# QKV weights loaded and split in column blocks beside the first projections, and binding scores issued in pairs

**Profiler page.** The page is one execution under the profiler, slowest core; times in us unless marked ns, Lnnn a source line. Parts: engine busy times, 40 slices in busy tenths (PEclk is TensorE's granted clock), DMA queues, the critical chain, the costliest instruction groups (busy, mean ns, idle before and its releaser), DMA issues. The chain is left out here.

```text
span 3341.8 us, 62425 instructions
## 1 busy us (share of the span) xinstructions
PE 3146.8 (94%) x24128; PEld 1707.6 (51%) x24128; DVE 2271.2 (68%) x3919; ACT 1744.6 (52%) x2123; POOL 1940.3 (58%) x2065
## 2 busy tenths in 40 slices
PE   0899999999999999999989799998999999999999
PEld 0355555555555555555544455554455665655444
DVE  8377777777777777777877687776466666652622
ACT  3277777777777777777667522222245555552000
POOL 2277777777777777777666522221466666641522
PEclk9999999999999999999999899999999999999999
DMA  4122222222222222222334654453222323223643
GB/s 189 41 62 71 65 71 68 71 65 72 68 78 64 71 71 65 73 66 65 109 111 127 197 166 158 152 165 118 97 83 102 104 106 107 103 76 126 219 155 145
DMA packets 277927, 344.11 MB, mean 103 GB/s; under 512 B 92289, under 2 KB 206977, under 8 KB 276610
## 3 DMA queue, kind: packets, MB, share of 16 engines
q1 hardware_dynamic: 272962, 323.33, 30.6%
q10 hardware_dynamic: 4608, 16.78, 1.3%
q0 software_dynamic: 64, 0.01, 0.0%
HBM read 200.95 MB, written 138.55 MB: 102 GB/s over the span
## 5 line engine op out<-in xcount | busy, mean ns | idle before, releaser
L734 DVE TENSOR_REDUCE nmax<-ring_ps 128x1 f32<-128x512 f32 x1024 | 677.4, 687 | 417.0 <-PE ring_ps L535 414.5
L858 POOL TENSOR_TENSOR elo<-e,ehi 128x1024 f16<-128x1024 f32 x256 | 670.1, 2618 | 354.5 <-ACT ehi L671 354.5
L665 ACT ACTIVATE e<-st_ps,exp_scale 128x1024 f32<-128x1024 f32 x512 | 571.3, 1116 | 368.7 <-PE st_ps L545 307.6
L584 PE MATMUL proj_ps<-xnT,arena 128*128 128x512 f16 x3072 | 748.9, 380 | 3.3 <-DVE xnT L779 2.5
L671 ACT ACTIVATE ehi<-st_ps,exp_scale 128x1024 f16<-128x1024 f32 x512 | 569.0, 1111 | 0.0
L1587 PE MATMUL f_ps<-wT,fxT 128*128 128x512 f16 x1920 | 433.9, 381 | 2.9 <-DMA fxT<-xT_scratch 2.9
L584 PEld LDWEIGHTS proj_ps<-xnT,arena 128*128 128x128 f16 x3072 | 272.0, 97 | 285.9 <-ACT stage L683 11.8
L535 PE MATMUL ring_ps<-ks,qs 96*128 96x512 f16 x1024 | 396.0, 387 | 16.9 <-DVE nmax L734 16.1
L545 PE MATMUL st_ps<-qs,ks 98*128 98x512 f16 x1024 | 392.3, 383 | 12.5 <-ACT ehi L671 11.2
L562 PEld LDWEIGHTS ctx_ps<-v_sb,ehi 128*128 128x128 f16 x4096 | 312.2, 97 | 153.1 <-DVE sums L761 37.7
L562 PE MATMUL ctx_ps<-v_sb,ehi 128*128 128x65 f16 x4096 | 371.7, 192 | 13.3 <-DVE sums L761 11.8
(11 more groups left out here) (233 smaller groups left out, 4658.6 us busy)
## 6 DMA issues: line engine op xcount, KB each, us to landing
qk_scratch<-qk_hl SPq DMA_DIRECT2D x128, 256.0 KB, 2.3
fxT<-xT_scratch SPq DMA_DIRECT2D x64, 512.0 KB, 3.5
qs<-qk_scratch SPq DMA_DIRECT2D x192, 128.0 KB, 2.7
ks<-qk_scratch SPq DMA_DIRECT2D x192, 128.0 KB, 2.9
arena<-x_scratch SPq DMA_DIRECT2D x48, 512.0 KB, 4.4
ctx_scratch<-ctx SPq DMA_DIRECT2D x64, 256.0 KB, 3.2
xb<-in_L_attn_a_x_dram SPq DMA_DIRECT2D x32, 512.0 KB, 4.3
x_scratch<-xb SPq DMA_DIRECT2D x32, 512.0 KB, 2.6
```

The lines of the kernel that those rows point to most:

```text
L584: mm = pe.matmul(proj_ps[:], wqk[:, wp, c, H * qk + P * g:H * qk + P * g + P], xnT[:, b % 2, xp, c, :], start=(n == 0), stop=(n == 23))
L665: nc.scalar.activation(e32[:, half], st_ps[:, half], ACT.Exp, scale=exp_scale[:, 0:1]).then_inc(e32_done, 1)
L734: dve.tensor_reduce(nmax[:, h % 2, c:c + 1], ring_ps[:, ring_max(h, c) % 2, :], AX.X, ALU.max, negate=True).then_inc(ring_free, 1)
L858: nc.gpsimd.tensor_tensor(elo[:, h % 2, 2:4, :], e32[:, 1], ehi[:, h % 2, 2:4, :], ALU.subtract).then_inc(elo_pool, 1)
```

**Timings so far.**

| | before |
|---|---|
| median of 3 runs | 3347.74 us (3346.71 to 3348.81) |
| profiled execution: own time, span | 3343.6 us, 3341.8 us |
| PE busy | 3146.8 us (94%) |
| DVE busy | 2271.2 us (68%) |
| ACT busy | 1744.6 us (52%) |
| POOL busy | 1940.3 us (58%) |
| mean granted PE clock | 0.989 |

**Computes.**

```python
x = x + attn_a(layernorm(x))      # qkv = x @ qkvw + qkvb, softmax, ctx @ ow + ob
x = x + ffn(layernorm(x))         # dense = x @ weight.T + bias, masked by cluster hits
x = x + attn_b(layernorm(x))      # see below
x = x + ffn(layernorm(x))
...
# attn_b
Q = xh * q_bind
K = xh * k_bind
V = xh * v_bind
scores = jnp.einsum('bthd,bshd->bhts', Q, K) * scale
attn = jnp.where(causal, jax.nn.sigmoid(scores * 4.0), 0.0)
out = jnp.einsum('bhts,bshd->bthd', attn, V)
```

**Patch.** The QKV weight is kept as six blocks of columns (QK columns of two groups of heads at a time, V in halves). Each block's raw f32 pieces are loaded into the place where the next block's f16 parts will lie (the last block's into e32 and ehi), so a block's hi pass waits for the lo passes of the block before it. The first phase and its barrier are gone: the first four tiles of x are loaded ahead of the weights, ACT instead of DVE normalises the first tiles, and maxima, splits, evictions and the statistics of x interleave in each engine's order. The first eight units alternate between two PSUM banks. The constant rows of ks are set by POOL instead of DVE, and POOL's two maxima over the partitions stand next to each other. The weight `wo` lies elsewhere in the arena. In the binding part the scores of a head come in two pairs of blocks with logits and a transpose between them, and at head 0 the first half of the feed-forward unit comes ahead of the scores.

```diff
-            wqk = part16(0, 32).rearrange("p (a c n) -> p a c n", a=2, c=C)
-            wv = part16(32, 48).rearrange("p (a c n) -> p a c n", a=2, c=C)
+            BLOCKS = (("QK", 0), ("V", 0), ("QK", 1), ("V", 1), ("QK", 2), ("QK", 3))
+            NB = len(BLOCKS)
+
+            def half_of(j, i, a):
+                return part16(8 * j + 4 * i + 2 * a, 8 * j + 4 * i + 2 * a + 2)
+
+            def wqk(g, qk, a, c):
+                return half_of(BLOCKS.index(("QK", g // 2)), qk, a)[:, 2 * P * c + P * (g % 2):2 * P * c + P * (g % 2) + P]
+
+            def wv(half, a, c):
+                return half_of(BLOCKS.index(("V", half)), c // 4, a)[:, S * (c % 4):S * (c % 4) + S]
...
+                def raw_of(j, i):
+                    if j < NB - 1:
+                        return part32(8 * (j + 1) + 4 * i, 8 * (j + 1) + 4 * i + 4)
+                    if i == 0:
+                        return e32[:].rearrange("p a h s -> p (a h s)")
+                    return ehi[:].rearrange("p a t s -> p (a t s)").bitcast(F32)
+
+                def raw_from(j, i):
+                    kind, n = BLOCKS[j]
+                    if kind == "QK":
+                        return qkvw[:, H * i + 2 * P * n:H * i + 2 * P * n + 2 * P].rearrange("(c p) n -> p c n", p=P)
+                    return qkvw[S * i:S * i + S, 2 * H + S * n:2 * H + S * n + S].rearrange("(c p) n -> p c n", p=P)
+
+                LOADS = [(j, i) for kind in ("QK", "V") for j in range(NB) if BLOCKS[j][0] == kind for i in range(2)]
+
+                def bank(u):
+                    return ring_ps[:, 1] if place[u] < len(PRO) and place[u] % 2 else proj_ps[:]
...
-                        for t in range(FIRST):
+                        for t in range(T):
+                            sp.dma_start(x_first(t), x_t[t // T, t % T]).then_inc(x0_in[t], 16)
+                        for n, (j, i) in enumerate(LOADS):
+                            piece = raw_of(j, i).rearrange("p (c n) -> p c n", c=C if BLOCKS[j][0] == "QK" else C // 2)
+                            sp.dma_start(piece, raw_from(j, i)).then_inc(qkv_in[n], 16)
+                        for t in range(T, FIRST):
+                            sp.wait_ge(x0_turned, 2 * (t - T) + 2)
...
+                                wait(pe, proj_free, place[u] - 1 if place[u] < len(PRO) else place[u])
...
+                                    pe.wait_ge(qkv_lo, 2 * BLOCKS.index(("QK", g // 2)) + 2)
...
+                        pe.wait_ge(p0_id, 2)
                         for t in range(T):
                             turn_first(t)
                         for i, u in enumerate(PRO):
                             unit(u, 0, 24)
-                            if i < 2:
-                                turn_first(T + i)
-                        pe.wait_ge(const_done, 4)
+                            if i in (4, 5):
+                                turn_first(T + i - 4)
+                        pe.wait_ge(const_done, 3)
+                        pe.wait_ge(ks_ones, 1)
                         pe.wait_ge(x0_lo, 2 * FIRST)
+                        pe.wait_ge(qkv_lo, 2 * NB)
+                        pe.wait_ge(proj_free, len(PRO))
...
+                        def weight_hi(j):
+                            v = BLOCKS[j][0] == "V"
+                            act.wait_ge(p0_sc, 6 if v else 3)
+                            for i in range(2):
+                                wait(act, qkv_lo, 2 * (j - 1) + i + 1)
+                                nc.scalar.activation(half_of(j, i, 0), raw_of(j, i), ACT.Copy, scale=sc[:, v:v + 1]).then_inc(qkv_hi, 1)
+
+                        normalise_first(0)
+                        normalise_first(1)
+                        hi_first(0)
+                        normalise_first(2)
+                        hi_first(1)
+                        normalise_first(3)
+                        hi_first(2)
+                        hi_first(3)
+                        weight_hi(0)
+                        act.wait_ge(bqk_done, 1)
+                        leave(PRO[0])
+                        weight_hi(1)
+                        leave(PRO[1])
+                        leave(PRO[2])
+                        weight_hi(2)
+                        leave(PRO[3])
+                        normalise_first(4)
+                        normalise_first(5)
+                        leave(PRO[4])
+                        hi_first(4)
+                        leave(PRO[5])
+                        weight_hi(3)
+                        hi_first(5)
+                        leave(PRO[6])
+                        weight_hi(4)
+                        leave(PRO[7])
+                        weight_hi(5)
+                        act.wait_ge(exp_ready, 1)
...
+                        def weight_max(n):
+                            kind, k = int(n >= C), n % C
+                            dve.wait_ge(qkv_in[n], 16)
+                            dve.tensor_reduce(mx[:, kind, k:k + 1], raw_of(*LOADS[n]), AX.X, ALU.max, apply_absolute_value=True).then_inc(p0_max, 1)
+
+                        def weight_scale(kind):
+                            k, done = (C, C + 2) if kind == 0 else (4, C + 8)
+                            if kind == 0:
+                                dve.wait_ge(b_in, 16)
+                            dve.tensor_reduce(mx[:, kind, k:k + 1], bias[:, 2 * C * kind:2 * C * kind + (C if kind else 2 * C)], AX.X, ALU.max,
+                                              apply_absolute_value=True).then_inc(p0_max, 1)
+                            dve.wait_ge(p0_max, done - 1)
+                            dve.tensor_reduce(m1[:, kind:kind + 1], mx[:, kind, 0:k + 1], AX.X, ALU.max).then_inc(p0_max, 1)
+                            dve.wait_ge(p0_all, kind + 1)
+                            scale_from_absmax(dve, m2[:, kind:kind + 1], es[:, kind:kind + 1], sc[:, kind:kind + 1], p0_sc, 3 * kind)
+
+                        def weight_lo(j):
+                            v = int(BLOCKS[j][0] == "V")
+                            for i in range(2):
+                                dve.wait_ge(qkv_hi, 2 * j + i + 1)
+                                dve.scalar_tensor_tensor(out=half_of(j, i, 1), in0=raw_of(j, i), scalar=sc[:, v:v + 1],
+                                                         in1=half_of(j, i, 0), op0=ALU.mult, op1=ALU.subtract).then_inc(qkv_lo, 1)
+
+                        for t in range(T):
+                            stats_first(t)
+                        for n in range(C):
+                            weight_max(n)
+                            if n < T:
+                                lo_first(n)
+                        weight_scale(0)
+                        dve.tensor_scalar(bqk[:], bias[:, 0:2 * C], sc[:, 0:1], None, ALU.mult).then_inc(bqk_done, 1)
+                        dve.scalar_tensor_tensor(out=exp_scale[:], in0=es[:, 0:1], scalar=float(HD) ** -0.5,
+                                                 in1=es[:, 0:1], op0=ALU.mult, op1=ALU.mult).then_inc(exp_ready, 1)
+                        weight_lo(0)
+                        for n in range(C, C + 4):
+                            weight_max(n)
+                        weight_scale(1)
+                        weight_lo(1)
+                        stats_first(4)
+                        stats_first(5)
+                        weight_lo(2)
+                        lo_first(4)
+                        weight_lo(3)
+                        lo_first(5)
+                        weight_lo(4)
+                        weight_lo(5)
...
+                        def weight_all(kind):
+                            pool.wait_ge(p0_max, C + 8 if kind else C + 2)
+                            nc.gpsimd.partition_all_reduce(m2[:, kind:kind + 1], m1[:, kind:kind + 1], P, RMAX).then_inc(p0_all, 1)
+
+                        with nc.allow_non_contiguous_dma(reason="a small bias, one feature per partition"):
+                            pool.dma_start(bias[:], qkvb.rearrange("(c p) -> p c", p=P)).then_inc(b_in, 16)
+                        nc.gpsimd.memset(ident[:], 0.0).then_inc(p0_id, 1)
+                        pool.wait_ge(p0_id, 1)
+                        nc.gpsimd.affine_select(out=ident[:], in_=ident[:], compare_op=ALU.not_equal, fill=1.0,
+                                                base=0, pattern=[[-1, P]], channel_multiplier=1).then_inc(p0_id, 1)
                         pool.wait_ge(const_done, 1)
-                        for t in range(FIRST):
+                        for t in range(T):
                             inv_deviation(t)
                             shift_x(t)
-                        for u in PRO:
+                        pool.wait_ge(shift_done, T)
+                        nc.gpsimd.memset(ks[3 * HD:3 * HD + 2], ONES_ROW).then_inc(ks_ones, 1)
+                        pool.wait_ge(ks_ones, 1)
+                        weight_all(0)
+                        weight_all(1)
+                        split(PRO[0])
+                        split(PRO[1])
```

(115 more changed lines are left out.)

**After the run.** The kernel now needs 1.6% less time.

The changed kernel takes 3293.1 us (median of 4 runs, 3291.52 to 3296.64) against 3347.69 us before (4 runs, 3346.71 to 3348.81). The ratio is 0.9838, 95% interval [0.9821, 0.9855].

The account below looks back on a forecast made before the run. Input transfers, DVE and ACT bound the prologue, PE's own matmuls the binding stage. 3347.74 - 46 (prologue) - 10 (binding) = 3292 us, 3278 to 3308 in 8 of 10 cases.

Parts of the forecast that it names:

- The forecast of the prologue: Prologue: x first, overlapped with the weight loads; the head loop starts near 100 instead of 145.57, minus 46 us.
- the step to 38 us: Prologue: eight QK maxima (18), statistics (6), four lo passes (5) and the transfers' start (5) bring DVE to about 38.
- The loads in 1 KB rows: Prologue, part of the strongest way to slower: with POOL's changes and ACT's order, 60 us more, 3362 us; slower 0.01.
- POOL's change from its maximum to ordinary operations: Prologue, part of the same way to slower: with 1 KB rows and ACT's order, 60 us more, 3362 us; slower 0.01.
- The binding part: Binding stage: PE idles only in front of the scores, at first heads of eight batches; net minus 10 us.
- The half unit in front: Binding stage, first heads: half an FFN unit (2.6 us) before the scores hides the 12.7 us wait for x's lo parts.
- The transposes between the pairs: Binding stage, first heads: they hide half of the scores' 6.9 us wait for the sigmoids.
- The half unit missing behind: Binding stage, behind the scores: about 0.7 us of new wait in each batch, before the weighted sum.

**Why the forecast held, and where its terms were off.**

The kernel became 54.6 us faster (3347.69 to 3293.1), and the main cause is the prologue: PE starts its projections on the first block of columns while the rest of the weights is still being split, and its head loop starts at 100.08 us instead of 145.57. With the prologue's part alone the kernel took 3307.19 us against 3348.51 on the same chip, 41.3 us less; with the binding order alone 3337.23 us, 11.3 us less.

**The forecast of the prologue (loop near 100, minus 46) was right, the step to 38 us partly by luck.** It followed DVE pass by pass: eight maxima, eight statistics passes with their aggregates and four lo passes were to end near 38, PE to start near 45, the last lo pass to end near 99. The trace has 37.5, 45.72 and 99.72. The terms given for the first of these (18 us of maxima, 6 of statistics, 5 of lo passes, 5 for the start) add up to 34 and not to 38; DVE's waits for transfers and for ACT (1.40, 1.25, 1.28 and 0.71 us), which had no term, make up the difference. The rest works because DVE and ACT do the same passes as before, at the durations that the old profile shows, and only their order against PE's changes. Most of the gain is that PE starts on the first block of columns: with the first unit held until all six blocks were split, and the rest of the new prologue kept, the loop started at 133.25 and the kernel took 3330.42 us. That start is worth 33.2 of the 45.5 us; x ahead of the weights, the missing barrier and the second bank share 12.3.

**The loads in 1 KB rows, a risk that it named, cost at most 2 us.** They are slower: a typical slice of the load moves 348 GB/s instead of 428. But at that rate a piece of 1 MB lands every 3 us, and DVE needs 2.29 for its maximum and, between the first ones, 1.28 for a lo pass of x. Among the eight maxima it waited only for the first piece (1.28 us) and the last (0.71 us).

**POOL's change from its maximum to ordinary operations, another risk that it named, was hidden.** Behind the second maximum over the partitions POOL stood 7.13 us before its next two-input operation (55.03 to 62.83), with the splits of the first two units to make. PE's units kept their step of 5.2 us. The Trainium skill, GPSIMD Engine Reference, section 2.1, puts about 6 us on the first call of a freshly loaded kernel, with no instruction of its own in the profile. This trace's gap of 7.1 us, marked "issue", is of that size; no row shows what POOL did in it, so that it is such a load is an inference.

```profile
54.80 0.35 POOL L946 PARTITION_ALL_REDUCE m<-m  x1 [16.38 <-DVE m L821]
55.03 0.67 POOL L940 CAST qk_hl<-stage 128x512 f16<-128x512 f32 x1
62.83 1.14 POOL L942 TENSOR_TENSOR qk_hl<-stage,qk_hl 128x512 f16<-128x512 f32 x1 [7.13 <-issue]
```

**The binding part: the half unit right, the pairs' gain in the wrong place.** Three terms were named. The half unit in front was to hide the 12.7 us for x's lo parts: 0.2 us are left. The transposes between the pairs were to hide half of the 6.9 us for the sigmoids (they stood at the first heads of six batches, not of all eight): 2.7 went, 4.2 are left. The half unit missing behind was to cost 0.7 us in each of eight batches, 5.6 in all: the weighted sum waited 7.7 us longer (0.7 to 8.4). With the half unit kept and the blocks of scores in one row again, it waited 5.7 us, 5.0 longer than before, so this term was sized well. The other 2.7 us are just what the transposes had taken off the sigmoids' wait: at the first heads the pairs moved a wait and saved nothing, where the forecast had half of 6.9. By these waits the gain is 7.5 us, where 10 was forecast. A fourth term was missing, since the forecast had PE idle only in front of the scores of the first heads: in the later heads of seven batches the sigmoids also held back the weight loads of the third and fourth block of scores, by 0.25 us each, and the matmuls ran late by 0.19 us a head, 4.0 us over 21 heads. The stage took 692.9 us in the old order, 685.4 with the half unit alone and 681.3 with the pairs as well, so the pairs gave 4.1. The stage thus gave 11.6 us, near the forecast by luck: an overrated term and a missing one met.

**Nothing was taken off for what comes back later, and some did.** The head loop is longer, 1741.5 to 1742.0 us in the four traces with the new prologue, against 1735.5 and 1738.3 in the two with the old. With the new prologue alone the loop started 46.7 us earlier (98.9) and the kernel took 41.3 us less. One piece can be placed, about 77 us into the loop: a DVE lo pass takes 2.95 to 2.98 us in all four, and the same pass 1.22 in both others. POOL reads SBUF for its own lo pass at that time, and what differs is who begins. In the new kernel POOL begins at 176.62 and DVE, at 176.85, is held up:

```profile
176.62 2.13 POOL L887 TENSOR_TENSOR elo<-e,ehi 128x1024 f16<-128x1024 f32 x1 [0.63 <-ACT ehi L630]
...
176.85 2.98 DVE L745 TENSOR_TENSOR elo<-e,ehi 128x1024 f16<-128x1024 f32 x1
```

In the old one DVE began first, and POOL took the longer:

```profile
221.82 1.22 DVE L752 TENSOR_TENSOR elo<-e,ehi 128x1024 f16<-128x1024 f32 x1
...
221.91 3.12 POOL L858 TENSOR_TENSOR elo<-e,ehi 128x1024 f16<-128x1024 f32 x1 [0.63 <-ACT ehi L671]
```

The Trainium skill, SBUF — State Buffer, section "Who interferes with whom", says that a DVE instruction with two SBUF inputs contends with a GpSimd instruction that reads SBUF, that the ports they share are an exclusive lock, and that issue order decides who blocks. Both pairs of lines agree with it. For this pass no run took the overlap away; for the last lo pass of the weights one did. That pass took 3.22 us beside POOL's split of a unit in the changed kernel, and 2.35 in the kernel that split all blocks before the first unit, where POOL was idle at that time. Back in the loop, PE waited 1.96 us for the maximum behind DVE's long pass. In the trace of the changed kernel the granted clock then stood at half (1.2 GHz) for 3.4 us from 180.7, which the old loop does not have there. By 130 us into the loop PE is 32 matmuls behind, about 3.7 us at 8.6 matmuls a microsecond. A second piece lies 1230 to 1330 us into the loop (PE busy 97.3 us in 100, where its neighbours have 99.2 to 99.6). The rows show the same there: DVE's lo pass begins 0.16 us behind POOL's and takes 3.05 us, PE waits 1.96 us for the maximum behind it, and the clock stands at half for 3.4 us.

```profile
1404.72 2.13 POOL L887 TENSOR_TENSOR elo<-e,ehi 128x1024 f16<-128x1024 f32 x1 [0.74 <-ACT ehi L630]
1404.88 3.05 DVE L745 TENSOR_TENSOR elo<-e,ehi 128x1024 f16<-128x1024 f32 x1
```

The old loop has such slow DVE passes too, three of 256 in the trace of the kernel before against four in that of the changed kernel, but PE's waits behind them are at most 1.28 us and the clock stays full. What shifts the order of the two engines at these places is open.

In the idle 8.40 us ahead of the loop the clock fell as well: it stood at half for 13.7 us, from 95.3 to 109.0. That does not explain the longer loop: the kernel that split all blocks first had only 0.88 us of idle there, 6.8 us at half, as many matmuls in its first 30 us of loop as the kernel before (156), and a loop of 1741.9 us.

**What to carry to other kernels.**

When a phase at the start only prepares operands, cut the operand the way the consumer walks it, here by columns, and let the consumer start on the first piece: that was 33 us, the reordering around it 12. The new start could be forecast here within a microsecond from the passes of the one engine that does most of the preparing, at their old durations and in their new order; the waits between them (4.6 us here) need a term too. For a stage in which PE is 96% busy, look at the weight loads' waits too: a stall of 0.25 us that PE's own rows do not show still delayed its matmuls by 0.19 us, and putting other work between two pairs of blocks took it away. Where a change only moves a wait, look for where it comes back: what the pairs took off the wait for the sigmoids at the first heads, the weighted sum waited longer.

**What the runs showed of the hardware.**

- Loads of the same matrix ran at 348 GB/s in 1 KB rows and at 428 GB/s in 8 KB rows (typical slices of the first 36 us).
- Two lo passes that overlap, one of DVE (1.22 us without a delay) and one of POOL (2.13), cost the later starter: DVE took 2.98 us when POOL had begun 0.23 us earlier, POOL 3.12 us when DVE had begun 0.09 us earlier. A shift of a fraction of a microsecond in the order decides which engine pays, and DVE paid at that place in all four traces with the new prologue. Another lo pass of DVE took 3.22 us beside a two-input operation of POOL and 2.35 us with POOL idle.
- After a maximum over the partitions POOL stood 7.13 us before an ordinary two-input operation, with one cast recorded between them; in two other traces of the same order 7.41 and 6.87 us.
- A wait that stood only in the rows of the weight loads, 0.25 us twice in a head, delayed that head's matmuls by 0.19 us.
